# A copy of xs in PSUM, denominators after y, and quotients in order, in a transformer block with routed experts

## The diff under test

ScalarE, for the first ten sequences, writes a second copy of xs to PSUM bank 5, and split_low reads xs from there. The choice's scratch moves from bank 5 to the free part of bank 4, so the denominators' matmuls now wait for the quotient of the step before, and are issued after the transposition of y instead of before the logits. Two small copies into the scratch move from step 2 to step 3. The reduction writes its results ordered by head, and the quotient then reads and writes rows in order.

```diff
--- before.py
+++ after.py
@@ -63,6 +63,7 @@
     assert N1 >= 12 and FIRST == NG - 2
     SPREAD = 6
     EARLY_Y = 2
+    SIDED = 10
     part_of = [0 if t < T1 else 1 for t in range(NT)]
 
     SCATTERS = 2 * NT
@@ -195,8 +196,8 @@
         def scratch(*shape):
             n = math.prod(shape)
             in_scratch[0] += n
-            assert in_scratch[0] <= 512
-            piece = ps[:, 5, in_scratch[0] - n:in_scratch[0]]
+            assert TPU * D + in_scratch[0] <= 512
+            piece = ps[:, 4, TPU * D + in_scratch[0] - n:TPU * D + in_scratch[0]]
             names = "abcd"[:len(shape)]
             sides = dict(zip(names, shape))
             return piece.rearrange(f"p ({' '.join(names)}) -> p {' '.join(names)}", **sides)
@@ -208,6 +209,7 @@
         ps_lg = scratch(MOST, E)
         ps_others = scratch(MOST, E)
         ps_second = scratch(MOST, E)
+        ps_xs = ps[:, 5, 0:TPU * D].rearrange("p (a d) -> p a d", a=TPU)
 
         def kv_home(u):
 
@@ -306,6 +308,7 @@
         xs_done = sem("xs_done")
         xh_done = sem("xh_done")
         xl_done = sem("xl_done")
+        xs_beside = sem("xs_beside")
         x2T_done = sem("x2T_done")
         x2T_out = sem("x2T_out")
         lg_done = sem("lg_done")
@@ -670,6 +673,10 @@
                 ins.then_inc(xs_done, 1)
                 act.wait_ge(xs_done, u + 1)
                 nc.scalar.activation(tiles(rows_h, u)[:, :, 0:D], xs[:, u % 4], ACT.Copy).then_inc(xh_done, 1)
+                if u < SIDED:
+                    if u >= 1:
+                        act.wait_ge(xl_done, u)
+                    nc.scalar.activation(ps_xs, xs[:, u % 4], ACT.Copy).then_inc(xs_beside, 1)
 
             def copy_x2T(u):
 
@@ -890,9 +897,11 @@
                 nc.vector.tensor_tensor(b2hml[:, 2], b2f[:, :], b2hml[:, 1], ALU.subtract).then_inc(b2_done, 1)
                 dve.wait_ge(small_in[4], 16)
                 link(nc.vector.tensor_scalar(br_s[:, :], br[:, :], X_SCALE, None, ALU.mult))
+
+            def second_sides():
+
                 link(nc.vector.tensor_copy(ps_br, br_s[:, :]))
                 link(nc.vector.tensor_copy(ps_iota, iota8[:, :]))
-
 
             def multiply(s, a):
                 t = s * TPU + a
@@ -911,23 +920,27 @@
 
             def reduce(s, a):
                 dve.wait_ge(m_done, 3 * s + 3)
-                nc.vector.tensor_reduce(nd[:, s % 2, a, :], m_s[:, a].rearrange("p (n i) -> p n i", i=DH), AX.X,
+                nc.vector.tensor_reduce(nd[:, s % 2, a].rearrange("p (h j) -> p j h", j=NPL),
+                                        m_s[:, a].rearrange("p (j h i) -> p j h i", j=NPL, i=DH), AX.X,
                                         ALU.add).then_inc(red_done, 1)
 
             def quotient(s):
                 par = s % 2
                 dve.wait_ge(red_done, (s + 1) * TPU)
-                ndp = nd[:, par].rearrange("p a (j h) -> p a j h", j=NPL)
-                link(nc.vector.tensor_scalar(rd, ndp[:, :, DH, :], DEN_EPS, None, ALU.add))
+                ndp = nd[:, par].rearrange("p a (h j) -> p a h j", j=NPL)
+                link(nc.vector.tensor_scalar(rd, ndp[:, :, :, DH], DEN_EPS, None, ALU.add))
                 link(nc.vector.reciprocal(rd, rd))
                 if s >= 2:
                     dve.wait_ge(yT_done, s - 1)
-                nc.vector.tensor_tensor(y_s[:, par].rearrange("p a (h j) -> p a j h", j=DH), ndp[:, :, 0:DH, :],
-                                        rd.unsqueeze(2).broadcast_to([P, TPU, DH, H]), ALU.mult).then_inc(y_done, 1)
+                nc.vector.tensor_tensor(y_s[:, par].rearrange("p a (h j) -> p a h j", j=DH), ndp[:, :, :, 0:DH],
+                                        rd.unsqueeze(3).broadcast_to([P, TPU, H, DH]), ALU.mult).then_inc(y_done, 1)
 
             def split_low(u):
                 dve.wait_ge(xh_done, u + 1)
-                nc.vector.tensor_tensor(tiles(rows_h, u)[:, :, D:2 * D], xs[:, u % 4], tiles(rows_h, u)[:, :, 0:D],
+                if u < SIDED:
+                    dve.wait_ge(xs_beside, u + 1)
+                whole = ps_xs if u < SIDED else xs[:, u % 4]
+                nc.vector.tensor_tensor(tiles(rows_h, u)[:, :, D:2 * D], whole, tiles(rows_h, u)[:, :, 0:D],
                                         ALU.subtract).then_inc(xl_done, 1)
 
             def places_of(g):
@@ -1080,6 +1093,8 @@
                     maxima_over_columns()
                 multiply(s, 1)
                 multiply_denominators(s)
+                if s == 3:
+                    second_sides()
                 if s == 1:
                     maxima_over_partitions()
                 if s - 4 in ended_by:
@@ -1263,6 +1278,7 @@
             def prefix_denominators(u):
                 if u >= 1:
                     pe.wait_ge(m_done, 3 * u)
+                    pe.wait_ge(y_done, u)
                 k = [qk[:, u * TPU + b, D:2 * D] for b in range(TPU)]
                 nc.tensor.matmul(ps[:, 4, 0:D], tri[:, :], k[0], start=True, stop=False)
                 nc.tensor.matmul(ps[:, 4, D:2 * D], tri[:, :], k[1], start=False, stop=False)
@@ -1358,7 +1374,6 @@
                     turn_x2(s - 3)
                 if s + 1 < U:
                     prefix(s + 1, 1)
-                    prefix_denominators(s + 1)
                 if s - 4 in ended_by:
                     ranks(ended_by[s - 4])
                 elif s == U - 1:
@@ -1367,6 +1382,8 @@
                 elif s >= 3:
                     logits(s - 3)
                 turn_y(s)
+                if s + 1 < U:
+                    prefix_denominators(s + 1)
                 if s - 4 in ended_by:
                     pe.wait_ge(rank_out, ended_by[s - 4] + 1)
                     if s == U - 3:
```

## The program it belongs to

```python
# x: 16 sequences x 256 tokens x 128, 16 heads of 8, 8 experts of 512, top 2
x = x + attn(layernorm(x))
x = x + ffn(layernorm(x))

# attn: causal linear attention
q, k, v = split(x @ W_attn + b_attn)
q, k = elu(q) + 1, elu(k) + 1
def step(carry, inp):
    kv = kv + kt[..., :, None] * vt[..., None, :]
    ksum = ksum + kt
    num = einsum('bhi,bhij->bhj', qt, kv)
    den = einsum('bhi,bhi->bh', qt, ksum)[..., None] + EPS
    return (kv, ksum), num / den
y @ W_proj + b_proj

# ffn: softmax over x @ Wr + br, the two best experts, their gates made to sum to 1
h = relu(einsum('bsd,edh->ebsh', x, W1) + b1)
expert_out = einsum('ebsh,ehd->ebsd', h, W2) + b2
einsum('bse,ebsd->bsd', routed, expert_out)
```

## The kernel as it stood

| | |
|---|---|
| median of 3 runs (lowest to highest) | 353.44 us (353.34 to 354.66) |
| the profiled execution, its span | 355.26 us, 353.5 us |
| TensorE matmul, busy | 294.8 us (83%) |
| VectorE | 285.2 us (81%) |
| GpSimd | 249.3 us (71%) |
| ScalarE | 222.9 us (63%) |
| L914, reduce, x32 | 1346 ns each |
| L925, quotient's product, x16 | 622 ns median |
| L930, split_low, x16, lowest / median / highest | 407 / 422 / 4796 ns |
| L672, ScalarE's copy to the high part, 90 to 190 us | 418 ns mean |
| waits of GpSimd from 80 to 332 us that are not "issue" | 6.4 us for var (L653), 3.6 us for L930, 2.1 us for L735, 3.2 us for casts and prefixes |

### Its profile

The page is one execution under the profiler, slowest core; times in us unless marked ns, Lnnn a source line. Parts: engine busy times, 40 slices in busy tenths (PEclk is TensorE's granted clock), DMA queues, the critical chain, the costliest instruction groups (busy, mean ns, idle before and its releaser), DMA issues.

```text
span 353.5 us, 7837 instructions
## 1 busy us (share of the span) xinstructions
PE 294.8 (83%) x2237; PEld 209.9 (59%) x2237; DVE 285.2 (81%) x623; ACT 222.9 (63%) x644; POOL 249.3 (71%) x251
## 2 busy tenths in 40 slices
PE   5899999989979999799867699999999999997000
PEld 5677845545545555555424477778888888886000
DVE  5888899999886999999899549997777777772196
ACT  2688711488878745245434886768888888882092
POOL 4639995454979998898777477777777777777300
PEclk9899999999999999899969589999999999997555
DMA  8990000000000000001111266525655454411397
GB/s 227 351 289 19 2 0 0 0 4 0 1 0 0 2 23 26 23 23 53 56 45 52 48 98 109 100 71 96 103 100 107 107 100 108 105 58 52 106 401 236
DMA packets 50026, 29.16 MB, mean 82 GB/s; under 512 B 34993, under 2 KB 44639, under 8 KB 49986
## 3 DMA queue, kind: packets, MB, share of 16 engines
q1 hardware_dynamic: 45142, 19.02, 22.4%
q0 software_dynamic: 4544, 9.38, 9.5%
q10 hardware_dynamic: 300, 0.27, 0.2%
HBM read 10.87 MB, written 12.67 MB: 67 GB/s over the span
## 4 chain that ended last, share of the span: by engine, by line
PE 41%; DVE 29%; issue 10%; ACT 9%; POOL 8%; DMA 2%; POOLq 0%; ACTq 0%; DVEq 0%; SPq 0%
PE ps L1260 9%; POOL y_rows L554 7%; PE ps L1259 5%; DVE nd L914 4%; DVE work L903 4%; PE ps L1233 3%; PE ps L1421 3%; PE ps L1423 2%; PE ps L1422 2%; DVE rows L930 2%; PE ps L1440 2%; PE ps L1441 2%; PE ps L1445 2%; DVE x L1194 2%; DVE wraw L1145 2%
## 5 line engine op out<-in xcount | busy, mean ns | idle before, releaser
L554 POOL DMA_INDIRECT y_rows<-kvt,yid x78 | 74.7, 958 | 23.8 <-issue 21.3
L520 POOL DMA_INDIRECT x_rows<-rows,pos_i x64 | 62.4, 975 | 21.7 <-issue 17.8
L722 ACT ACTIVATE ps<-ps,b1s 128x256 f32<-128x256 f32 x156 | 60.4, 451 | 16.3 <-PE ps L1423 14.1
L1145 DVE TENSOR_TENSOR wraw<-ps,wraw 128x1024 f16<-128x1024 f32 x39 | 47.7, 1224 | 21.1 <-ACT wraw L728 20.8
L1421 PE MATMUL ps<-wraw,w1h 128*128 128x256 f16 x156 | 43.3, 278 | 0.8 <-issue 0.6
L1423 PE MATMUL ps<-wraw,w1l 128*128 128x256 f16 x156 | 43.1, 276 | 0.0
L1422 PE MATMUL ps<-wraw,w1h 128*128 128x256 f16 x156 | 43.1, 276 | 0.0
L914 DVE TENSOR_REDUCE nd<-work 128x144 f32<-128x1152 f32 x32 | 41.8, 1346 | 0.4
L1440 PE MATMUL ps<-w,wraw 128*128 x312 | 40.4, 221 | 0.0
L1441 PE MATMUL ps<-w,wraw 128*128 x312 | 40.4, 222 | 0.0
L903 DVE TENSOR_TENSOR work<-ps,qk 128x1024 f32<-128x1024 f32 x32 | 37.9, 1214 | 2.2 <-PE ps L1260 2.2
(11 more groups left out here) (243 smaller groups left out, 741.0 us busy)
## 6 DMA issues: line engine op xcount, KB each, us to landing
qk<-y_rows SPq DMA_DIRECT2D x8, 512.0 KB, 6.5
wraw<-in_L_ffn_W_dram SPq DMA_DIRECT2D x1, 2048.0 KB, 11.1
out_dram<-x SPq DMA_DIRECT2D x8, 256.0 KB, 4.2
x<-in_L_attn_x_dram SPq DMA_DIRECT2D x3, 512.0 KB, 7.0
y_rows<-kvt,yid POOLq DMA_INDIRECT x78, 2.4
x_rows<-empty SPq DMA_DIRECT2D x9, 130.0 KB, 3.4
x_rows<-rows,pos_i POOLq DMA_INDIRECT x64, 2.3
wraw<-x_rows SPq DMA_TRANSPOSE x39
```

Of the source, the lines that this page charges most:

```text
L520: nc.gpsimd.indirect_dma_start(out=x_rows, out_offset=bass.IndirectOffsetOnAxis(ap=pos_i[:, c, t:t + 1], axis=0), in_=rows[:, t, :], in_of ...
L554: nc.gpsimd.indirect_dma_start(out=y_rows, in_=ysb[:, n % YG, g], in_offset=None, out_offset=bass.IndirectOffsetOnAxis(ap=yid[:, n, g:g + ...
L722: ins = nc.scalar.activation(o, o, ACT.Relu, bias=b1s[:, bass.ds(e * HC + c, 1)])
L1145: nc.vector.tensor_tensor(hl[:, n % HB], inner(n), hh[:, n % HB], ALU.subtract).then_inc(lo_done, 1)
```

## Forecast, written ahead of the run

Ahead of the experts, the prediction took the TensorE and ScalarE loop and GpSimd's queue to bound the kernel. With about 4.5 us gained on the path behind the power for sequence 11, it summed 353.4 - 4.2 = 349.2 us, range 346.3 to 352.3.

## On the chip

Change in run time: -1.3%.

The changed kernel takes 349.96 us (median of 6 runs, 349.73 to 351.59) against 354.64 us (6 runs, 353.34 to 355.64) for the kernel before, whose three further runs have a median 2.0 us above that of its first three (355.44 and 353.44 us): a ratio of 0.9873, with a 95% interval of 0.9847 to 0.9900. The profiled spans are 348.0 and 353.5 us. 0.5 us of these 5.5 arises before step 0, where the two kernels do the same: VectorE's first multiplication of step 0 begins at 46.72 us instead of 47.19 us, and in the traces of the experiments it begins anywhere from 47.20 to 47.56 us.

What follows compares the result with a forecast made beforehand.

Steps and rivals of the forecast that it cites:

- two things bind, the loop and GpSimd's queue: Ahead of the experts: a TensorE and ScalarE loop repeating every 8.77 us, and GpSimd without real wait from about 115 to 196 us.
- The stall of the split: VectorE's split of xs beside GpSimd's multiplications: 4.80 us falls to near 0.42 us, freeing 4.4 us, about 2 to 3 on the path.
- The 0.66 us of denominators: Three pairs of denominator matmuls of 0.22 us leave the TensorE and ScalarE loop: 0.66 us a step, some ten steps.
- the copies would hurt only where ScalarE also casts weights: ScalarE pays one more copy of about 0.42 us a step, harmful only where it also casts weights.
- The ordered quotient, 0.2 us of 0.62: The quotient with rows in order may save 0.2 us of 0.62, mostly off the path.
- The path 7 to 8 us ahead by 170 us: The path, taken alone without GpSimd's queue, becomes 7 to 8 us shorter by 170 us.
- 4.5 us of it left behind the power for sequence 11: ScalarE waits for this GpSimd power, queued behind scatters and ending at 179.1 us before; from there the path is about 4.5 us earlier.
- The queue's head start: What GpSimd's queue gains before 115 us, about 1.7 us; the power for sequence 11 moves only by that.
- the wait before the scatter at 201.02 us: GpSimd's 3.39 us wait there can hand on to GpSimd the path's lead of about 4.5 us.
- TensorE's restart at its low clock: While ScalarE waits for the power of sequence 11, TensorE, idle before, restarts at its low clock; no size given.
- The experts only shift: The experts, with GpSimd and TensorE both nearly full, only shift in time.
- The strongest way to a slower time: Added copies delay casts, GpSimd's low weight parts and its queue, and the reduction slows: about 355 us; chance of slower 0.06.

## Afterwards

### Why the prediction was right

The prediction was 349.2 us with a range of 346.3 to 352.3 us, from 353.4 us; measured were 349.96 us, against 354.64 us for the kernel before. The gain was put at 4.2 us and is 4.7 us; that the time itself came within 0.8 us also owes something to the kernel before, which in six runs lay 1.2 us above the 353.4 us.

**The main cause.** The denominators' matmuls left the loop of TensorE and ScalarE, which went from 8.77 to 8.14 us a step. In the first steps that brings ScalarE's variances and weight casts forward, on which GpSimd still waits there. By 118 us GpSimd's queue is 2.9 us ahead (starts aligned), and since it has next to no gap from then on, it keeps this lead up to the power that sequence 11 needs. The last scatter is 5.1 us earlier. The other 2 us come between that power and the first scatter of the last two groups, before which GpSimd waits 2.70 us instead of 4.61 us. The runs show the cause from three sides. With this one move alone the kernel took 351.48 us, a ratio of 0.9874 (0.9829 to 0.9918), not to be told from the whole change (0.9873), though the trace of its slowest execution shows only 2.6 us of the 5.1 us. With 4.2 us of extra work for GpSimd alone, in step 8 of the changed kernel, the last scatter came 4.35 us later and the ratio went back to 0.9973. With the path 4.5 us earlier at step 14, by a power issued ahead of five scatters, the last scatter came only 0.7 us earlier.

**That two things bind, the loop and GpSimd's queue: right.** It was read from GpSimd's waits, which from 115 to 196 us are nearly all "issue", the 0.3 us between two scatters, and not work that comes late.

**The stall of the split, 4.4 us in one place, of which 2 to 3 us were put on the path: the stall went, but its place in the argument is smaller than it looks.** All ten splits with an operand in PSUM took 0.42 us. With the split reading SBUF again, and without the added copies, the 16 splits took 15.6 us together as in the kernel before, and the path was 5.3 us later at step 12, more than the 2 to 3 us. But the end moved by 0.2 us (350.60 us, a ratio of 0.9853). Taking the stalls away and paying for it with ScalarE's copies is worth 0.2 us at the end. The Trainium skill (SBUF — State Buffer, "SBUF: two separate sides") states that VectorE's operations with two inputs in SBUF and GpSimd's operations that read SBUF share a port pair under an exclusive lock. The trace agrees: 4.80 us with both inputs in SBUF, beginning at 131.78 us while GpSimd's power ran and ending at 136.58 us, 0.3 us after its two products; 0.42 us with one input in PSUM beside the same kinds of products.

**The 0.66 us of denominators: right.** Measured is 0.63 us (8.77 to 8.14 us). That the copies would hurt only where ScalarE also casts weights was right too: they take 0.37 us each, and GpSimd waits 1.39 us instead of 1.04 us for a cast in steps 3 and 4.

**The ordered quotient, 0.2 us of 0.62: the size was right (0.42 us), the effect small.** Alone it gave 355.27 us, a ratio of 0.9988 (0.9965 to 1.0012), because TensorE's denominators stood before the first turns of y. With the old order put back in the changed kernel the last scatter came about 0.4 us later.

**The path 7 to 8 us ahead by 170 us, 4.5 us of it left behind the power for sequence 11: right in kind, and nearly in size.** It was 8.9 us ahead at step 12 and 4.9 us at step 14. Two terms were mis-sized. The queue's head start was put at 1.7 us and was 2.9 us. That left 2.5 us of the forecast gain to be handed on at the wait before the scatter at 201.02 us, and 2.0 us were. The two errors have opposite signs and partly cancel. TensorE's restart at its low clock came as forecast, 5.6 us at about half clock, but it takes nothing from the gain: the kernel before ran at 0.65 to 0.67 of its clock in that place.

**The experts only shift: right.** GpSimd's last stretch, from the scatter behind the last power to the last one, takes 127.5 us before and 127.3 us after.

The strongest way to a slower time was that the added copies delay the casts and so GpSimd's queue, with a slower reduction. The first half exists (0.35 us per wait, twice) and is outweighed; the reduction stayed at 1.35 us.

Open is which part of the change gives the 2 us behind the power. With the denominators moved alone, the trace has a span of 351.1 us; with the ordered quotient and the scratch in bank 4 as well (split from SBUF) it has 348.9 us, though the quotient is worth only about 0.4 us. With the denominators alone the path is 1.7 us later at step 12, and TensorE takes 3.63 us for four prefix matmuls at 178 us, against 1.95 us for the same four in the other kernel. That its granted clock had dropped there (0.70) would explain 1.7 us; that execution was 1.35 us above its kernel's median. The move of the scratch, with the wait that it brings, was in no run alone. No run isolates it, and the ratios (0.9874 and 0.9853) do not separate the two.

### What to carry to other kernels

Look for the engine whose waits are nothing but its own issue overhead over a long stretch: what the end gains is what that engine's queue gains before the stretch begins (here 2.9 us) and in the few real waits left behind it (here 2.0 us), and large stalls elsewhere may be worth next to nothing (here 0.2 us). A path that runs ahead of such a queue stops at the next value that the queue delivers, here for 7.20 us. Delaying the suspected engine alone by a known amount is a cheap test: here 4.2 us in gave 4.35 us out.

### What the runs showed of the hardware

- A split on VectorE with both inputs in SBUF began during GpSimd's power (131.38 to 132.11 us) and ended only behind two further GpSimd products, at 136.58 us: three instructions of GpSimd in a row went ahead of it. With its fp16 input left in SBUF and the fp32 one in PSUM all ten splits took 414 to 418 ns; six of them ran beside a product or a weight's low part on GpSimd, three beside its scatters.
- Writing the product's 256 values per row in order, and reading one input in runs of eight, instead of writing with a stride of 8, took it from 622 to 420 ns; the reduction, whose 144 results now go out with a stride, did not change (1346 to 1348 ns).
- GpSimd's stream of scatters kept a pace of 1.26 us each whatever the other engines did: 127.3 to 127.6 us for the 101 scatters of the last stretch in all eight kernels.
